# Second attention on 32-bit Q and spread K, values placed by TensorE, 16-bit halves in the projection

**Trace summary.** How to read it: one execution, slowest core, us unless ns; L and a number is a source line. 1 busy time by engine, 2 the same in 40 slices (tenths; PEclk the granted TensorE clock), 3 DMA queues, 4 the chain that set the end, 5 groups by cost and what they waited for, 6 DMA issues and landing times.

```text
span 109.6 us, 2867 instructions; the slowest of 8 cores (107.1 to 109.6 us)
## 1 busy us (share of the span) xinstructions
PE 93.6 (85%) x1078; PEld 82.6 (75%) x1078; DVE 74.8 (68%) x203; ACT 59.8 (55%) x149; POOL 30.6 (28%) x77
## 2 busy tenths in 40 slices
PE   4965999899999999999989999598199509999991
PEld 4954998798989887889868989597187508998750
DVE  0055874798897968787898889895085606868931
ACT  4407830999687538795378353495135402498220
POOL 6930144074540221756185000000700000064000
PEclk9999999999999999999999999999976995569996
DMA  2989999999999446000004385269679847200121
GB/s 62 314 203 297 318 336 331 329 343 312 394 300 173 149 147 138 0 0 3 0 6 136 65 122 165 51 88 158 157 103 187 96 35 126 54 0 0 42 72 63
DMA packets 12961, 16.10 MB, mean 147 GB/s; under 512 B 4434, under 2 KB 9748, under 8 KB 12820
## 3 DMA queue, kind: packets, MB, share of 16 engines
q1 hardware_dynamic: 12948, 15.92, 56.9%
HBM read 13.62 MB, written 2.30 MB: 145 GB/s over the span
## 4 chain that ended last, share of the span: by engine, by line
PE 51%; DMA 23%; DVE 8%; SPq 8%; ACT 5%; issue 3%; POOL 1%; ACTq 0%; DVEq 0%; POOLq 0%
PE ps L1378 10%; DMA xs<-qk_scratch 7%; PE ps L1370 6%; DMA v<-w_tok_in 6%; PE ps L1371 6%; PE ps L1372 6%; DMA v_scratch<-v2s 5%; DMA qk_scratch<-qk 5%; PE ps L1611 4%; SPq L516 4%; PE ps L1580 3%; PE ps L1390 2%; PE ps L1568 2%; DVE xs L1015 2%; PE ps L1424 2%
## 5 line engine op out<-in xcount | busy, mean ns | idle before, releaser
L1370 PE MATMUL ps<-w_tok,xs 128*128 128x192 f16 (+1 forms) x66 | 16.3, 247 | 3.2 <-DVE xs L1015 2.2
L734 ACT ACTIVATE raw<-ps 46x192 f32<-46x192 f32 (+3 forms) x34 | 10.8, 356 | 12.2 <-PE ps L1604 7.4
L1372 PE MATMUL ps<-w_tok,xs 128*128 128x192 f16 (+1 forms) x66 | 16.2, 246 | 0.0
L1371 PE MATMUL ps<-w_tok,xs 128*128 128x192 f16 (+1 forms) x66 | 16.2, 246 | 0.0
L688 POOL TENSOR_TENSOR o<-raw,rc 46x192 f32<-46x192 f32 x10 | 5.1, 506 | 37.1 <-DVE rc L1201 36.6
L1015 DVE TENSOR_TENSOR xs<-raw,xs 128x512 f16<-128x512 f32 (+2 forms) x18 | 10.6, 622 | 5.8 <-ACT xs L734 5.8
L799 ACT ACTIVATE xn<-h,nb,rs 128x192 f32<-128x192 f32 (+3 forms) x24 | 10.5, 486 | 1.4 <-POOL nb L673 1.4
L1568 PE MATMUL ps<-xs 48*46 48x46 f16 (+1 forms) x192 | 4.8, 197 | 7.4 <-DMA xs<-qk_scratch 6.3
L1568 PEld LDWEIGHTS ps<-xs 48*64 48x64 f16 (+1 forms) x192 | 4.2, 114 | 8.7 <-DMA xs<-qk_scratch 6.8
L1181 DVE TENSOR_REDUCE mx<-ps 110x12 f32<-110x552 f32 x8 | 5.7, 729 | 7.1 <-PE ps L1568 7.0
L734 ACT ACTIVATE xs<-raw 128x512 f16<-128x512 f32 (+1 forms) x18 | 10.2, 605 | 0.5 <-DMA raw<-x 0.3
(11 more groups left out here) (147 smaller groups left out, 261.8 us busy)
## 6 DMA issues: line engine op xcount, KB each, us to landing
raw<-x SPq DMA_DIRECT2D x3, 768.0 KB, 13.5
v<-zeros_in SPq DMA_DIRECT2D x1, 1836.0 KB, 22.3
raw<-x SPq DMA_DIRECT2D x6, 256.0 KB, 8.3
late<-late_in SPq DMA_DIRECT2D x1, 1294.5 KB, 19.6
v<-w_tok_in SPq DMA_DIRECT2D x3, 384.0 KB, 6.9
xs<-qk_scratch SPq DMA_DIRECT2D x8, 103.5 KB, 4.5
early<-early_in SPq DMA_DIRECT2D x1, 800.0 KB, 10.1
o<-zeros_in SPq DMA_DIRECT2D x1, 768.0 KB, 27.0
```

Of the source, the lines that this page charges most:

```text
L734: return nc.scalar.activation(out_, in_, ACT.Copy, scale=scale)
L1370: mm(dst, stat[0], mov[0], start=start, stop=False)
L1371: mm(dst, stat[0], mov[1], start=False, stop=False)
L1372: return mm(dst, stat[1], mov[0], start=False, stop=stop)
```

**Timings so far.**

- time, median of 3 runs (lowest, highest): 113.04 us (112.27, 120.82)
- time of the profiled execution: 111.55 us
- its span, slowest core (all cores): 109.6 us (107.1 to 109.6)
- busy PE / DVE / ACT / POOL: 93.6 / 74.8 / 59.8 / 30.6 us
- DMA: 16.10 MB, 147 GB/s

**Computes.**

```
h = patches(x) @ W.T + b                       # 46 tokens of 192 a sample
h = h + attn1(layernorm(h))                    # one head, causal mask
y = layernorm(h)
qkv = y @ W_qkv.T + b_qkv + sparse_out         # top-2 of 8 experts of rank 16
q, k, v = 12 heads of 16
attn = softmax(q @ k.T * 16 ** -0.5)           # inside each sample of 46 tokens
h = h + (attn @ v) @ W_proj.T + b_proj
```

**Patch.** Q and K leave the result banks in 32 bits. VectorE writes for every head a copy of K in which only that head's 16 rows are kept (`kx`, with `own_rows` from `head_masks`), so that one 32-bit product of up to 128 rows gives eight heads' scores of a sample, and a second the other four. The values of a pair are made by TensorE at the place where they are needed, two samples by two parts, with a product with zero weights for the free places (`cv`). P and the values are 32-bit; the projection takes the attention's output and its weights in 16-bit halves (`o2l`, `prh`, `prl`). Both scratches, their transfers and the zero loads are gone. The orders of the engines' lists and `RING` are new, with fewer fillers. (The diff is cut to its core; `ke`, `qe`, `kx` work by batches.)

```diff
+SCORES_AT = 512 - FIRST_HEADS * NT
...
-            def clear_v2():
-                sp.wait_ge(s_wl, PARTS)
-                sp.dma_start(v2_flat.bitcast(F32).rearrange("p (r c) -> p r c", c=ZEROS), zeros(v2_flat.shape[1] // 2 // ZEROS, ZEROS)).then_inc(s_v2z, 16)
...
-            def stack(a, i, part, heads):
-                n = PT * len(BATCHES[a])
-                by_dim = scratch.rearrange("(d w) r n -> d w r n", d=HD)[:, heads, part, PT * BATCHES[a][0]:PT * BATCHES[a][0] + n]
-                rows = slice(SLOT * (a % 2) + i, SLOT * (a % 2) + 3 * HD, 3)
-                sp.dma_start(qk3[rows, a // 2, heads, 0:n], by_dim).then_inc(s_q3[a], 16)
-            def stack_h(a):
-                for g in range(a + 1):
-                    sp.wait_ge(s_qkw[0][g], 16)
-                stack(a, 0, 0, slice(0, 2 * HEADS))
-                stack(a, 1, 0, slice(0, HEADS))
-                stack(a, 2, 0, slice(HEADS, 2 * HEADS))
-            def stack_l(a):
-                for g in range(a + 1):
-                    sp.wait_ge(s_qkw[1][g], 16)
-                stack(a, 1, 1, slice(HEADS, 2 * HEADS))
-                stack(a, 2, 1, slice(0, HEADS))
...
-                n = len(BATCHES[a])
-                for b in range(2):
-                    for odd in range(2):
-                        by_key = bass.AP(v_scratch.tensor, v_scratch.offset + (PT * BATCHES[a][0] + NT * b) * 2 * V_RUN + V_RUN * odd,
-                                         [[2 * V_RUN, V_ROWS], [PT * 2 * V_RUN, n], [1, V_RUN]])
-                        sp.dma_start(v2[SLOT * odd:SLOT * odd + V_ROWS, a, b, odd, 0:n].rearrange("p a h l e -> p a (h l e)"),
-                                     by_key).then_inc(s_v2[a], 16)
...
+            def head_masks():
+                nc.gpsimd.memset(own_rows[:], 1.0).then_inc(s_own, 1)
+                pool.wait_ge(s_own, 1)
+                nc.gpsimd.affine_select(out=own_rows[:], in_=own_rows[:], compare_op=ALU.is_ge, fill=0.0, base=0,
+                                        pattern=[[-HD, FIRST_HEADS]], channel_multiplier=1).then_inc(s_own, 1)
+                pool.wait_ge(s_own, 2)
+                nc.gpsimd.affine_select(out=own_rows[:], in_=own_rows[:], compare_op=ALU.is_ge, fill=0.0, base=HD - 1,
+                                        pattern=[[HD, FIRST_HEADS]], channel_multiplier=-1).then_inc(s_own, 1)
...
+            def prh():
+                act.wait_ge(s_late, 16)
+                copy(w_pr[:, 0], late_w("pr", 2)[0:HALF], WS).then_inc(s_wh2, 1)
...
-            def qkh(g, c):
-                a, b = COLS[g]
-                act.wait_ge(p_qk, 3 * g + c + 1)
+            def qk_out(to, g, chunk, first, n):
+                a, b = BATCH_COLS[g]
+                act.wait_ge(p_qk, 3 * g + chunk + 1)
                 act.wait_ge(s_bq, 1)
-                nc.scalar.activation(qk[:, 0, c, a:b], bank("qk", 3 * g + c)[:, 0:b - a], ACT.Identity,
-                                     bias=b_qk[:, c:c + 1]).then_inc(s_qkh, 1)
-            def cvh(t):
-                n = TILES[t][1]
-                act.wait_ge(p_cv, t + 1)
-                copy(v2s[0:n, t, :, :, 0, 0:HD].rearrange("p s h e -> p (s h) e"),
-                     bank("cv", t)[0:n, 0:D].rearrange("p (h e) -> p h e", e=HD), VS / WS).then_inc(s_cvh, 1)
+                return nc.scalar.activation(to, bank("qk", 3 * g + chunk)[first:first + n, 0:b - a], ACT.Identity,
+                                            bias=b_qk[first:first + n, chunk:chunk + 1])
+            def qe(g, c):
+                a, b = BATCH_COLS[g]
+                n = (P, DB)[c]
+                qk_out(q2[0:n, c, a:b], g, 2 * c, 0, n).then_inc(s_q2, 1)
+            def ke(g, c):
+                a, b = BATCH_COLS[g]
+                n = (P, DB)[c]
+                if g:
+                    act.wait_ge(s_spread, 2 * (g - 1) + c + 1)
+                qk_out(k2[0:n, c, 0:b - a], g, 1 + c, P - n, n).then_inc(s_k2, 1)
+            def cvh(p):
+                act.wait_ge(p_cv, p + 1)
+                if p == 0:
+                    act.wait_ge(s_v2c, 3)
+                copy(v2[:, p, :, :, :, 0:HD].rearrange("p b s j e -> p (b s j) e"),
+                     bank("cv", p)[:, 0:2 * D].rearrange("p (h e) -> p h e", e=HD), VS / WS).then_inc(s_cv, 1)
...
-            def qkl(g, c):
-                a, b = COLS[g]
-                dve.wait_ge(s_qkh, 3 * g + c + 1)
-                nc.vector.scalar_tensor_tensor(out=qk[:, 1, c, a:b], in0=bank("qk", 3 * g + c)[:, 0:b - a], scalar=b_qk[:, c:c + 1],
-                                               in1=qk[:, 0, c, a:b], op0=ALU.add, op1=ALU.subtract).then_inc(s_qkl, 1)
-            def cvl(t):
-                n = TILES[t][1]
-                dve.wait_ge(s_cvh, t + 1)
-                if t == 0:
-                    dve.wait_ge(s_v2c, 2)
-                low(v2s[0:n, t, :, :, 1, 0:HD].rearrange("p s h e -> p (s h) e"),
-                    bank("cv", t)[0:n, 0:D].rearrange("p (h e) -> p h e", e=HD),
-                    v2s[0:n, t, :, :, 0, 0:HD].rearrange("p s h e -> p (s h) e"), VS / WS, s_cvl)
+            def kx(g, c):
+                a, b = BATCH_COLS[g]
+                n = (P, DB)[c]
+                if g == 0:
+                    dve.wait_ge(s_own, 3)
+                    dve.wait_ge(p_tok, NTILE)
+                dve.wait_ge(s_k2, 2 * g + c + 1)
+                for head in range(*SPLIT[c]):
+                    own = head - SPLIT[c][0]
+                    last = nc.vector.tensor_scalar(spread[0:n, head, a:b], k2[0:n, c, 0:b - a], own_rows[0:n, own:own + 1], None, ALU.mult)
+                last.then_inc(s_spread, 1)
             def mx2(p):
                 dve.wait_ge(p_s, p + 1)
-                nc.vector.tensor_reduce(mx[0:ROWS, p].rearrange("p (a h) -> p a h", a=2), scores2(p), AX_X, ALU.max).then_inc(s_mx, 1)
+                nc.vector.tensor_reduce(mx[0:ROWS, p], scores2(p), AX_X, ALU.max).then_inc(s_mx, 1)
             def sh(p):
                 dve.wait_ge(s_mx, p + 1)
                 if p > 1:
                     dve.wait_ge(s_p2, p - 1)
-                nc.vector.tensor_tensor(df[0:ROWS, p % 2].rearrange("p (a h) k -> p a h k", a=2), scores2(p),
-                                        mx[0:ROWS, p].rearrange("p (a h) -> p a h", a=2).unsqueeze(3).to_broadcast([ROWS, 2, 6, NT]),
+                nc.vector.tensor_tensor(df[0:ROWS, p % 2], scores2(p), mx[0:ROWS, p].unsqueeze(2).to_broadcast([ROWS, HEADS, NT]),
                                         ALU.subtract).then_inc(s_df, 1)
-            def p2l(p):
-                dve.wait_ge(s_p2h, p + 1)
-                nc.vector.tensor_tensor(p2T_used(p, 1), ps_p_used(p), p2T_used(p, 0), ALU.subtract).then_inc(s_p2l, 1)
...
+            def o2l(p):
+                dve.wait_ge(s_o2h, p + 1)
+                nc.vector.tensor_tensor(o2T_used(p, 1), ps_ot_used(p), o2T_used(p, 0), ALU.subtract).then_inc(s_o2T, 1)
...
-            def cv(t):
-                n = TILES[t][1]
-                if t == 0:
+            def cv(p):
+                if p == 0:
+                    pe.wait_ge(s_none, 1)
+                    pe.wait_ge(s_x2z, 2)
                     pe.wait_ge(s_wl2, LATE_LOW["v2"])
-                pe.wait_ge(s_adl, t // TPG + 1)
-                bank_free(pe, "cv", t)
-                dst = bank("cv", t)[0:n, 0:D]
-                deep_product(dst, lambda i: x2T[:, i, tile_cols(t)], lambda i: w_v2[:, i, :], True, False)
-                split_product(dst, [adT[:, part, tile_cols(t)] for part in range(2)],
-                              [w_lora[:, part, 2 * D:3 * D] for part in range(2)], False, True).then_inc(p_cv, 1)
+                pe.wait_ge(s_adl, BATCH_OF[p] + 1)
+                bank_free(pe, "cv", p)
+                blocks = bank("cv", p)[:, 0:2 * D].rearrange("p (b s e) -> p b s e", b=2, s=2)
+                for s in range(2):
+                    rows = slice(SLOT * s, SLOT * (s + 1))
+                    mm(blocks[rows, :, 1 - s, :], none[:], w_lora[:, 0, 0:D].rearrange("p (b e) -> p b e", b=2), start=True, stop=True)
+                for b in range(2):
+                    cols = slice(PT * p + NT * b, PT * p + NT * b + SLOT)
+                    terms = [(x2T[:, tokens, cols], w_v2[:, weights, :]) for tokens, weights in ((0, 0), (0, 1), (1, 0), (2, 2), (3, 2))]
+                    terms += [(adT[:, tokens, cols], w_lora[:, weights, 2 * D:3 * D]) for tokens, weights in ((0, 0), (0, 1), (1, 0))]
+                    for n, (tokens, weights) in enumerate(terms):
+                        for s in range(2):
+                            last = mm(blocks[SLOT * s:SLOT * (s + 1), b, s, :], tokens, weights[:, D // 2 * s:D // 2 * (s + 1)],
+                                      start=n == 0, stop=n == len(terms) - 1)
+                last.then_inc(p_cv, 1)
             def s_(p):
                 a = BATCH_OF[p]
-                pe.wait_ge(s_q3[a], 80)
+                pe.wait_ge(s_q2, 2 * a + 2)
+                pe.wait_ge(s_spread, 2 * a + 2)
```

(349 more changed lines are left out.)

312 lines of the change are left out of this document (120 added, 192 removed), and 26 rows, old and new, of the table RING.

**After the run.** The kernel now needs 4.6% less time.

The changed kernel takes 107.09 us (median of 4 runs, 106.9 to 107.66) against 112.66 us of the kernel before in the same comparison: ratio 0.954, 95% interval 0.942 to 0.966. The profiled core has a span of 105.1 us where it was 109.6.

What follows compares the result with a forecast made beforehand. From about 64 us the kernel was taken as bound first by transfers, then by TensorE. Gains of 13 us minus 7 us of added work gave 6 us less, perhaps 8 with the shorter way: 105.5 us, range 99 to 113.

Steps and rivals of the forecast that it cites:

- 5 us of idle time: From about 64 us to the end: removing the Q, K and value transfers gains about 5 us of TensorE idle.
- 2 us of low clock: TensorE's four microseconds at a granted clock of 0.50: removing the transfers gains 2 us.
- leaving out about half of the fillers gains 4 us: TensorE's filler products, 6.1 us of them: about half stay, and 4 us are counted as gained.
- 16-bit halves save 2 us in the projection: Projection: six 16-bit products at about 0.6 us a tile replace two 32-bit ones at 0.93, gaining 2 us.
- scores add 4 us: Attention scores on TensorE: four 32-bit products a pair, 1.3 us or less if overlapped; plus 4 us over eight pairs.
- values 2: Values on TensorE: 34 products of 96 columns a pair, about 0.9 us overlapped against 0.7 before; plus 2 us.
- the products with P 1: Products of P with values: twelve 32-bit ones replace eighteen 16-bit ones on TensorE; plus 1 us.
- strongest way to the other side: Partition halves not overlapping for 32-bit data: scores up to 16 us more, values 10; about 121 us; slower by over 2%: 0.13.
- VectorE is not the bound: VectorE loses the low halves of Q, K, V and P, gains the spreading: about even, not the bound.
- a shorter way from exponent to output: Attention from exponent to output: a shorter way makes the net saving perhaps 8 us in place of 6.

**Why the prediction was right in its direction and close in its time.**

Forecast 105.5 us with a range of 99 to 113; measured 107.09. The main cause of the gain is that TensorE no longer waits for the round trips of Q, K and the values through memory. The old kernel with those transfers alone left out took 105.12 us, 7.7 us less, more than the whole change's gain of 5.6 us. The step from there to the changed kernel is 2 us the other way: on the profiled cores TensorE's idle time is 10.9 us in both, and its busy time rises from 92.1 to 94.2 us.

- The prediction said that the transfers cost about 5 us of idle time and 2 us of low clock. Right: with the transfers alone left out TensorE's idle time fell from 16.0 to 10.9 us, and its busy time for the same products by 1.5 us. In the changed kernel the four microseconds at a granted clock of 0.50 are at 1.00.
- It said that leaving out about half of the fillers gains 4 us. As a gain by itself this step failed. Without the 54 late fillers the old kernel's ratio was 0.996 (0.987 to 1.005). With the transfers gone as well, taking them out made it 5.7 us slower (105.12 to 110.82 us), and the loss went with the clock: in one execution a core at a mean granted clock of 0.983 took 101.7 us and one at 0.886 took 109.0 us. The changed kernel does with ten late fillers, 44 fewer, and the mean clocks of its cores are 0.981 to 1.000, where they were 0.915 to 0.967. That its heavier products took over what the fillers did for the clock is likely, but no run takes these products away alone. The Trainium skill, TensorE: Matmul & The Clock Gate, Part 1, puts it as "the default state is throttled, and activity releases the throttle". The traces agree in this: in the kernel before, the granted clock is 0.59 from 80 to 84 us, behind four microseconds with 1.45 us of work.
- It said that 16-bit halves save 2 us in the projection. TensorE's time for the six tiles did fall, from about 5.4 us at full clock to 2.9. But about 1.5 us of this come from cutting the rows into chunks of 96 and 96 and not 128 and 64 (0.66 us a tile in 32 bits, not 0.86 to 0.93), and only 1.0 us from the halves (0.49 us a tile). The halves bought nothing in the time of the kernel: with a 32-bit projection in the changed kernel it was 106.70 us, not distinguishable from 107.09, while the median spans of the two dies rose by 0.6 and 0.4 us.
- It said that scores add 4 us, values 2 and the products with P 1, if products on the two halves of the partitions overlap. The mechanism is shown: with the same products in an order that does not alternate the kernel took 117.76 us, 10.7 more, scores 2.40 us a pair in place of 1.21. The sizes were too small. Scores add 5.3 us over eight pairs against the 0.55 us that a pair took, and 5.9 against the 0.47 us of the kernel without transfers; the prediction took this 0.55 us for 21 of the 24 products, but it holds all of them. Values add 3.1 us (7.0 for eight pairs against 4.0 for six tiles; the prediction counted eight times 0.7 before). The products with P add about 1.8 us (0.82 a pair against 0.59 at full clock). Together that is 10 to 11 us and not 7. The Trainium skill, TensorEngine Tiling (Array Packing), Theoretical Speedup, has up to 2 times for a small dimension of at most 64; the scores agree with 1.98, the values show 1.4 (0.94 to 0.68).
- Its strongest way to the other side was no overlap, at about 121 us. The reordered kernel is that case, and it took 117.76: slower than the old kernel, ratio 1.047. The gain of the whole change hangs on the loops of the scores, the values and the products with P being nested so that they alternate.
- It said that VectorE is not the bound. Nearly: with 7.4 us of VectorE's spreading left out the time was 105.38 us, about 2 us less.
- It took up to 2 us more off for a shorter way from exponent to output. No run isolates this; the measured gain of 5.6 us is that of its sum without it.

So the sum came out close partly by luck. TensorE's work grew by 10 to 11 us where 7 was forecast; against it stand 4.8 us of fillers and 2.5 us of projection, where 4 and 2 were forecast. Worked out from these rows that leaves about 3 us more TensorE time than in the old kernel without transfers, as an estimate; its busy time shows 2.1, and the prediction had 1. The terms for fillers and projection hold as places on TensorE that other work took, not as time won.

What stays open is how the 2 us given back divide between the heavier products and the changed clock and order; no run changed the new kernel's products one at a time.

**What to carry to other kernels.**

A wait on a round trip through memory may be worth more than the transfer-free version of the work costs on the busiest engine, as here (7.7 us against about 2); leave the transfers out by reading ready data of the same shape to see the ceiling (105.1 us here) before writing the replacement. When outputs use half of the partitions, let the products on the two halves alternate. Do not count filler products as removable work: make a run with only the fillers taken out, and look at the granted clock of every core, for they may be what holds it.

**What the runs showed of the hardware that was not expected.**

- Filler products of TensorE can be worth more than their time: 54 of them, 5.8 us busy, removed in the kernel without transfers, cost 5.7 us. Seen on one core, its clock was at the 1.2 GHz level for twelve microseconds, behind eight with TensorE busy for 3 of every 4 us and no wait of more than 1.0 us. Another core of the same execution, busy for 2.59 and 3.31 us in the same two windows, had the full clock there and then 0.87 and 0.70 for eight microseconds, so the busy share of these windows alone does not say when the clock falls.
- 32-bit products overlap across the two halves of the output partitions almost fully (2.40 to 1.21 us for products of 368, 368, 184 and 184 columns); 16-bit ones of 96 columns less (0.94 to 0.68 us for 32).
- Two 32-bit products of 192 columns took 0.93 us with 128 and 64 rows and 0.66 us with 96 and 96 rows. The Trainium skill, TensorEngine Tiling (Array Packing), Key Properties, says that changing the tiling mode drains TensorE, which would fit; no run here isolates it.
- Of six stores issued within 2.7 us the last ones sometimes land late: the longest time to landing was 3.4 and 3.8 us on two of eight cores in the changed kernel and 3.1 to 3.6 us on three of eight with less spreading, but at most 1.7 us on all eight with the products reordered, at the same spacing. With 3.5 us between first and last it was at most 1.8 us on all eight. The cause is not known.
